# Layernorm: three banks for centred values and one for variances, odd pairs copied by VectorE, a one-element root first on ScalarE

**Trace summary.** One profiled execution on the slowest core, in us unless ns is written; L12 is line 12 of the kernel. 1 busy time (PEld: TensorE's weight loads), 2 busy tenths in 40 slices (PEclk: granted clock), 3 DMA queues, 4 the chain that ended last, 5 costly groups with the idle time before them and its releaser, 6 DMA issues. The chain is left out here.

```text
span 2236.2 us, 43671 instructions
## 1 busy us (share of the span) xinstructions
PE 1638.7 (73%) x14668; PEld 1125.0 (50%) x14668; DVE 1607.0 (72%) x4097; ACT 1358.2 (61%) x3357; POOL 676.3 (30%) x1047
## 2 busy tenths in 40 slices
PE   3679987997645555655567698576666699999985
PEld 1478873444522222222234464465555478888853
DVE  5546656997679888988846554799999546656644
ACT  1247764453059999999971202189999556666640
POOL 2145544443130000000013221266666323333322
PEclk8789998997579999999997756889999889999995
DMA  5000011000000000000000000000000000000001
GB/s 149 1 11 15 15 37 65 29 29 1 1 6 1 1 1 1 1 1 1 1 1 0 0 0 0 2 11 10 9 10 10 1 1 1 1 1 1 1 1 42
DMA packets 28992, 26.40 MB, mean 12 GB/s; under 512 B 11170, under 2 KB 23120, under 8 KB 28672
## 3 DMA queue, kind: packets, MB, share of 16 engines
q1 hardware_dynamic: 27360, 22.26, 3.4%
q0 software_dynamic: 864, 1.43, 0.2%
q10 hardware_dynamic: 576, 0.26, 0.0%
HBM read 16.96 MB, written 2.34 MB: 9 GB/s over the span
## 5 line engine op out<-in xcount | busy, mean ns | idle before, releaser
L1408 PE MATMUL f_sum_ps<-f_value,f_cols 128*32 128x282 f32 x4096 | 271.0, 406 | 232.3 <-ACT f_value L1424 214.9
L1408 PEld LDWEIGHTS f_sum_ps<-f_value,f_cols 128*32 128x32 f32 x4096 | 121.6, 110 | 381.7 <-ACT f_value L1424 266.6
L1424 ACT ACTIVATE f_value<-f_sin_at 128x4512 f32<-128x4512 int16 x64 | 252.7, 3948 | 8.5 <-DVE f_sin_at L1463 8.5
L1424 ACT ACTIVATE f_value<-f_cos_at 128x4512 f32<-128x4512 int16 x64 | 252.6, 3948 | 0.0
L1455 DVE TENSOR_SCALAR f_angle<-normed,f_scale,f_shift 128x2256 int16<-128x2256 f32 x128 | 180.1, 1449 | 0.0
L787 PE MATMUL f_s_ps<-f_k_all,f_qbd 128*128 128x141 f32 x576 | 97.3, 308 | 96.9 <-ACT f_prob L864 87.4
L1896 POOL TENSOR_TENSOR a_prob<-a_prob,a_rinv 128x384 f32<-128x384 f32 x96 | 79.5, 828 | 247.8 <-DVE a_rinv L2065 247.8
L1371 POOL TENSOR_TENSOR h<-h,normed 128x1128 f32<-128x1128 f32 x2 | 5.1, 2570 | 490.4 <-ACT normed L1428 490.4
L2018 ACT ACTIVATE a_prob<-a_s_ps,a_negmax 128x141 f32<-128x141 f32 x288 | 105.3, 375 | 76.0 <-DVE a_negmax L2053 73.8
L787 PEld LDWEIGHTS f_s_ps<-f_k_all,f_qbd 128*128 128x128 f32 x576 | 78.0, 197 | 119.5 <-ACT f_prob L864 70.6
L1463 DVE TENSOR_SCALAR f_sin_at<-f_angle 128x4512 int16<-128x4512 int16 x64 | 85.4, 1335 | 42.9 <-ACT f_value L1424 42.6
(11 more groups left out here) (363 smaller groups left out, 4499.1 us busy)
## 6 DMA issues: line engine op xcount, KB each, us to landing
m_share<-expert_share SPq DMA_DIRECT2D x8, 512.0 KB, 7.6
m_w<-in_m_w SPq DMA_DIRECT2D x16, 256.0 KB, 2.8
f_qbd<-f_q_all SPq DMA_DIRECT2D x256, 8.8 KB, 1.8
a_qbd<-a_q_all SPq DMA_DIRECT2D x128, 17.6 KB, 1.9
out_h<-h SPq DMA_DIRECT2D x4, 564.0 KB, 4.3
tok_x<-in_x SPq DMA_DIRECT2D x4, 512.0 KB, 12.9
h<-in_txt POOLq DMA_DIRECT2D x1, 1232.0 KB, 12.3
w_f_we<-in_f_we SPq DMA_DIRECT2D x1, 1024.0 KB
```

The costliest lines, as they stand in the source:

```text
L1408: mm = pe.matmul(sum_ps[j % 2][q][32 * p:32 * (p + 1), 0:N], cols[:, j, r, cs], value[a % 3][:, i, t0:t0 + N], start=(r == 0 and cs == 1), ...
L1424: act.activation(value[a % 3][:], at[k % 2][:], ACT.Sin, bias=-math.pi, scale=STEP).then_inc(value_made, 1)
```

**Old kernel.**

| | before |
|---|---|
| time, median of 3 runs | 2233.33 us (2232.2 to 2236.32) |
| profiled execution: its own time | 2237.93 us |
| profiled execution: span of the trace | 2236.2 us |
| mean granted TensorE clock | 0.891 |
| busy, share of the span: TensorE | 1638.7 us, 73% |
| VectorE | 1607.0 us, 72% |
| ScalarE | 1358.2 us, 61% |
| GpSimd | 676.3 us, 30% |

**Computes.**

```python
def _layernorm(x, axis=-1, eps=1e-05):
    m = jnp.mean(x, axis=axis, keepdims=True)
    v = jnp.var(x, axis=axis, keepdims=True)
    return (x - m) / jnp.sqrt(v + eps)

h = h + _L0_attn_ref(_layernorm(h, axis=-1), ...)
h = h + _L0_ffn_ref(_layernorm(h, axis=-1), ...)
...
h = h + _L3_ffn_ref(_layernorm(h, axis=-1), ...)
```

**Patch.** The two banks for centred values become three, and the two for variances become one. ScalarE squares and copies only the even pairs; VectorE copies the odd ones, units 0 and 1 ahead of its first reciprocal, unit u+2 between the reciprocal and the scaling of unit u. The counter of centred pairs is split in two, one for each engine that copies, and the scaling waits for both. ScalarE's first instruction in each call is a root of one element a partition, whose result nobody reads.

```diff
-    PAIRS = 4
+    PAIRS, BANKS = 4, 3
...
-        cent_ps = [ps(f"cent{s}", [P, 512]) for s in range(2)]
-        var_ps = [ps(f"var{s}", [P, 512]) for s in range(2)]
+        first = sb("first", [P, 1])
+        cent_ps = [ps(f"cent{s}", [P, 512]) for s in range(BANKS)]
+        var_ps = ps("var", [P, 512])
...
             def _(pe):
                 def means(u):
                     for k in range(PAIRS):
                         n = PAIRS * u + k
-                        if n >= 2:
-                            pe.wait_ge(cent_made, pair0 + n - 1)
-                        if n >= 2 and k % 2 == 0:
-                            pe.wait_ge(sq_act, 2 * unit0 + n // 2)
-                        pe.matmul(cent_ps[k % 2][:, 0:N], core.centre[:], of_pair(pair(u, k)),
+                        if n >= BANKS:
+                            pe.wait_ge((cent_act, cent_ve)[(n - BANKS) % 2], half0 + (n - BANKS) // 2 + 1)
+                        pe.matmul(cent_ps[n % BANKS][:, 0:N], core.centre[:], of_pair(pair(u, k)),
...
                 def variances(u):
...
-                    if u >= 2:
-                        pe.wait_ge(std_made, unit0 + u - 1)
+                    if u:
+                        pe.wait_ge(std_made, unit0 + u)
...
             def _(pool):
...
-                        pool.wait_ge(cent_made, pair0 + PAIRS * u + k + 1)
+                        pool.wait_ge(cent_ve, half0 + 2 * u + k // 2 + 1)
...
             def _(act):
                 def centre(u):
-                    for k in range(PAIRS):
-                        act.wait_ge(mean_made, pair0 + PAIRS * u + k + 1)
-                        if k % 2 == 0:
-                            if u >= 2:
-                                act.wait_ge(var_made, unit0 + u - 1)
-                            act.activation(sq[u % 2][:, k], cent_ps[k % 2][:, 0:N], ACT.Square).then_inc(sq_act, 1)
-                        act.activation(cent[u][:, k], cent_ps[k % 2][:, 0:N], ACT.Copy).then_inc(cent_made, 1)
+                    for k in range(0, PAIRS, 2):
+                        n = PAIRS * u + k
+                        act.wait_ge(mean_made, pair0 + n + 1)
+                        if u >= 2:
+                            act.wait_ge(var_made, unit0 + u - 1)
+                        act.activation(sq[u % 2][:, k], cent_ps[n % BANKS][:, 0:N], ACT.Square).then_inc(sq_act, 1)
+                        act.activation(cent[u][:, k], cent_ps[n % BANKS][:, 0:N], ACT.Copy).then_inc(cent_act, 1)
...
+                act.activation(first[:], core.eps[:], ACT.Sqrt)
                 for u in range(UNITS):
                     centre(u)
                     if u:
...
             def _(ve):
+                def centre(u):
+                    for k in range(1, PAIRS, 2):
+                        n = PAIRS * u + k
+                        ve.wait_ge(mean_made, pair0 + n + 1)
+                        ve.tensor_copy(cent[u][:, k], cent_ps[n % BANKS][:, 0:N]).then_inc(cent_ve, 1)
...
                 def scale(u):
                     ve.wait_ge(spread_made, unit0 + u + 1)
+                    ve.wait_ge(cent_act, half0 + 2 * (u + 1))
+                    ve.wait_ge(cent_ve, half0 + 2 * (u + 1))
...
+                centre(0)
+                if UNITS > 1:
+                    centre(1)
                 for u in range(UNITS):
                     reciprocal(u)
-                    ve.wait_ge(cent_made, pair0 + PAIRS * (u + 1))
+                    if u + 2 < UNITS:
+                        centre(u + 2)
                     scale(u)
```

More of the change, by code:

```diff
@@ L298, in layernorm @@
         std = [sb(f"std{u}", [P, N]) for u in range(UNITS)]
-        cent_ps = [ps(f"cent{s}", [P, 512]) for s in range(2)]
-        var_ps = [ps(f"var{s}", [P, 512]) for s in range(2)]
+        first = sb("first", [P, 1])
+        cent_ps = [ps(f"cent{s}", [P, 512]) for s in range(BANKS)]
+        var_ps = ps("var", [P, 512])
         rstd_ps = [ps(f"rstd{k}", [P, 512]) for k in range(PAIRS)]
-        mean_made, cent_made, sq_act, sq_pool, var_made, std_made, rstd_made, spread_made, normed_made = core.norm_sems
+        mean_made, cent_act, cent_ve, sq_act, sq_pool, var_made, std_made, rstd_made, spread_made, normed_made = core.norm_sems
         unit0 = core.norms
-        pair0 = PAIRS * unit0
+        pair0, half0 = PAIRS * unit0, PAIRS // 2 * unit0
         core.norms += UNITS
@@ L315, in means @@
                         n = PAIRS * u + k
-                        if n >= 2:
-                            pe.wait_ge(cent_made, pair0 + n - 1)
-                        if n >= 2 and k % 2 == 0:
-                            pe.wait_ge(sq_act, 2 * unit0 + n // 2)
-                        pe.matmul(cent_ps[k % 2][:, 0:N], core.centre[:], of_pair(pair(u, k)),
+                        if n >= BANKS:
+                            pe.wait_ge((cent_act, cent_ve)[(n - BANKS) % 2], half0 + (n - BANKS) // 2 + 1)
+                        pe.matmul(cent_ps[n % BANKS][:, 0:N], core.centre[:], of_pair(pair(u, k)),
                                   start=True, stop=True).then_inc(mean_made, 1)
                 def variances(u):
-                    pe.wait_ge(sq_act, 2 * (unit0 + u + 1))
-                    pe.wait_ge(sq_pool, 2 * (unit0 + u + 1))
-                    if u >= 2:
-                        pe.wait_ge(std_made, unit0 + u - 1)
+                    pe.wait_ge(sq_act, half0 + 2 * (u + 1))
+                    pe.wait_ge(sq_pool, half0 + 2 * (u + 1))
+                    if u:
+                        pe.wait_ge(std_made, unit0 + u)
                     for k in range(PAIRS):
-                        mm = pe.matmul(var_ps[u % 2][k * ROWS:(k + 1) * ROWS, 0:N], core.mean_mat[:, 0:ROWS], sq[u % 2][:, k],
+                        mm = pe.matmul(var_ps[k * ROWS:(k + 1) * ROWS, 0:N], core.mean_mat[:, 0:ROWS], sq[u % 2][:, k],
                                        start=True, stop=True)
@@ L363, in centre @@
                 def centre(u):
-                    for k in range(PAIRS):
-                        act.wait_ge(mean_made, pair0 + PAIRS * u + k + 1)
-                        if k % 2 == 0:
-                            if u >= 2:
-                                act.wait_ge(var_made, unit0 + u - 1)
-                            act.activation(sq[u % 2][:, k], cent_ps[k % 2][:, 0:N], ACT.Square).then_inc(sq_act, 1)
-                        act.activation(cent[u][:, k], cent_ps[k % 2][:, 0:N], ACT.Copy).then_inc(cent_made, 1)
+                    for k in range(0, PAIRS, 2):
[5 more added lines that the diff above has]
+                        act.activation(cent[u][:, k], cent_ps[n % BANKS][:, 0:N], ACT.Copy).then_inc(cent_act, 1)
                 def root(u):
                     act.wait_ge(var_made, unit0 + u + 1)
-                    act.activation(std[u][:], var_ps[u % 2][:, 0:N], ACT.Sqrt, bias=core.eps[:, 0:1]).then_inc(std_made, 1)
+                    act.activation(std[u][:], var_ps[:, 0:N], ACT.Sqrt, bias=core.eps[:, 0:1]).then_inc(std_made, 1)
+                act.activation(first[:], core.eps[:], ACT.Sqrt)
                 for u in range(UNITS):
@@ L2205, in build @@
         core.norm_sems = [core.keep(nc.semaphore("ln_" + n)) for n in
-                          ("mean_made", "cent_made", "sq_act", "sq_pool", "var_made", "std_made", "rstd_made", "spread_made", "normed_made")]
+                          ("mean_made", "cent_act", "cent_ve", "sq_act", "sq_pool", "var_made", "std_made", "rstd_made", "spread_made", "normed_made")]
         core.h = ctx.enter_context(nc.sbuf_tensor("h", [P, TOKPAD], F32))
```

**After the run.** New time over old: 0.9935, so faster.

| | before | after |
|---|---|---|
| time, median of 5 runs | 2233.33 us (2229.54 to 2236.6) | 2219.14 us (2218.33 to 2219.58) |
| ratio, with its 95% interval | | 0.9935 (0.9921 to 0.995) |
| profiled execution: its own time | 2237.93 us | 2218.88 us |
| profiled execution: span of the trace | 2236.2 us | 2217.1 us |
| mean granted TensorE clock | 0.891 | 0.896 |

The change took 14.2 us off the median; the forecast was 14.8. VectorE works 22 us more than before and ScalarE 16 us less, and the kernel is faster all the same: in layernorm the waits set the time.

The account below looks back on a forecast made before the run. Layernorm's own chain, lead-in plus VectorE's loop, was taken to bound its eight calls: 2.0 us for each of seven full calls and 1.4 for the short one, 15.4 us, less some 0.7 for copies, giving 2218.5 us, range 2209 to 2227.

Parts of the forecast that it names:

- The load on the path of a full call: Layernorm lead-in: nearly all of ScalarE's 1.28 us table load lies on the path; the new first instruction moves it into a wait.
- TensorE without pauses: Layernorm lead-in: with three banks, emptied by two engines, TensorE should make the centred pairs without pauses; sixteen matmuls take 6.2 us.
- The lead-in of a full call: Up to the first reciprocal: 9.25 us becomes 7.5, gaining 1.75, up to 2.3; 2.0 taken for each of seven calls.
- The call of one unit: The layernorm call with a single unit: put down as gaining 1.4 us.
- The loop of units: VectorE's reciprocal, spread and scaling, 4.31 us a unit: should stay as is; copies just fit, allowed some 0.7 us in all.

**Why the prediction was right in sum and off in three terms.**

The main cause, outright: in each full call of layernorm two waits stood ahead of the first reciprocal, and both went. ScalarE's load of its function table, 1.28 us, stood between the variances and the root; with the new first root it runs beside the first centred pair, and the time from the variances to the reciprocal fell from 2.46 to 1.28 us a call, 8.2 us over seven calls. TensorE paused for a free bank while it made the first eight pairs; with the third bank it does not in six of the seven calls, and the time up to the variances fell from 7.20 to 6.00 us a call, 8.4 us. Adding the first root alone to the kernel before took 7.2 us off the time (2232.04 to 2224.85); the full change without it still took 11.0 us off (to 2221.04). In the layernorm calls of the profiled executions the two parts add up: 8.4 us less with the first root alone, 10.4 us less with the rest of the change alone, 19.1 us less with both. In the medians they do not (7.2 and 11.0 against 14.2), and the traces show why such totals need not: the stages between the calls, where nothing was changed, took 1905.66 to 1912.06 us in the seven kernels. The load itself is worth less once the third bank is there: ScalarE is then done earlier, and 0.84 us of the load is exposed a call, not 1.18.

**The load on the path of a full call** was read rightly. It showed in the profile before as a load that began as the variances ended. In the kernel before it ran from 1765.42 to 1766.70, between these two rows of ScalarE (timeline):

```profile
1764.71 0.70 ACT L370 ACTIVATE a_ln_cent<-a_ln_cent_ps 128x282 f32<-128x282 f32 x2
...
1766.72 0.50 ACT L374 ACTIVATE a_ln_std<-a_ln_var_ps,eps 128x282 f32<-128x282 f32 x1
```

The load began 0.01 us after ScalarE's last copy ended, and the root 0.02 us after the load. The root ended 0.52 us after the load; the 0.55 us that the prediction gave for that reach to the start of the reciprocal. The Trainium skill, in "ScalarE: Activation LUTs", section "What ACT_TABLE_LOAD costs", gives the load as about 1283 ns and adds a drain of about 1380 ns to each switch. All eight loads here took 1283 ns, but no drain stands beside this one; the measurement decides, and what went was 1.2 us a call, not 2.66.

**TensorE without pauses** was right, by another way than the diff suggests. The prediction took three banks emptied by two engines as one thing. With three banks and all copies left on ScalarE the kernel took 2219.07 us, the same; with VectorE's copies and two banks 2236.08 us. VectorE's copies are not needed, and they do harm without the third bank: the spread of the first two units then comes after a pair of matmuls that waits for VectorE's copy, and a unit takes 5.22 us instead of 4.24.

**The lead-in of a full call** was put at 2.0 us shorter, between 1.75 and 2.3; on average it was 2.37 us shorter in the profiled pair, and that it came so near is partly luck. The sum was made for one call: sixteen matmuls in 6.2 us and a lead-in of 7.5 us. In that call the matmuls took 6.96 us, with a granted clock of 0.64 in the lead-in where it had been 0.83 before, and the lead-in went from 9.25 to 8.16 us, a gain of 1.1. The other six gained 1.9 to 3.4 us, the most in the last call, which was through its lead-in in 6.06 us with the clock at 1.00. There sixteen matmuls took 1.67 + 2.75 = 4.42 us of TensorE's time, 0.28 us each; the prediction had taken 0.305 us for the fast ones, from a row of four. So the sum had the fast matmuls too dear and the slow stretch too short, and the two miss in opposite directions.

**The call of one unit** is a step that failed: 1.4 us was put down as its gain, and its lead-in went from 6.83 to 7.22 us. The load was never on its path. In the kernel before (timeline):

```profile
528.62 1.28 ACT L374 ACT_TABLE_LOAD   x1
528.68 0.66 POOL L359 TENSOR_TENSOR a_ln_sq<-a_ln_cent 128x282 f32<-128x282 f32 x1 [1.79 <-ACT a_ln_cent L370]
...
529.49 1.17 PE L329 MATMUL a_ln_var_ps<-a_ln_sq,mean_mat 128*32 128x282 f32 x8 [1.32 <-POOL a_ln_sq L359]
530.71 0.50 ACT L374 ACTIVATE a_ln_std<-a_ln_var_ps,eps 128x282 f32<-128x282 f32 x1 [0.80 <-PE a_ln_var_ps L329]
```

With one unit the variances wait for GpSimd's square of the last pair; the load ends at 529.90, the variances at 530.66. A full call has a second unit to centre between those, so its load comes later. What was left was the clock: 0.58 in this lead-in before, 0.50 after, the lower of its two levels (1.2 GHz). TensorE's eight matmuls of centred values, without a pause now, took 4.10 us; before, they were done 3.76 us after the first began, with a pause of 0.31 us.

**The loop of units** is the second step that failed, in size and sign: copies were to cost some 0.7 us in all, and the 29 units took 2.8 us less (134.98 to 132.14). The copies fit into VectorE's wait for the spread, as forecast: two took 0.74 us of 0.95. The gain has nothing to do with them: with all copies on ScalarE the units took 4.24 us as well. The diff also moved the wait on the centred counter, which stood ahead of the wait on the spread, behind it; with the spread's wait put last again, the units of 4.23 and 4.88 us became 4.33 and 4.98; in the kernel before they took 4.30 and 4.95. At 0.07 us for each of 29 units this is 2.0 us of the 2.8. The rest is put down to units whose spread and variances fell into a faster or slower clock (the spread's eight matmuls took 0.76 us in some units and 1.32 in others); no run shows that part by itself.

**The sum.** Forecast 15.4 - 0.7 = 14.7 us; medians 14.2; profiled pair 19.1. By the trace the prediction left out some 2.6 us in the lead-ins and 3.5 us in the loop and had 1.8 us too much in the short call. That is some 4.4 us too little for the profiled pair. It met the median all the same because the profiled execution before is itself 4.6 us slower than the median of its kernel, from which the 14.7 us were taken off. So the two waits were read rightly, and the closeness of 2218.5 to 2219.14 is partly luck.

**Still open:** where the kernel before spends the 4.6 us by which its profiled execution is longer than its median, since no other execution of it has a trace. The single bank for variances was never run apart from the rest, so its own cost is not known.

**What to carry to other kernels.**

A table load is worth moving where nothing else ends after it: look for the load in the timeline, see which instruction ends last before the function's first use, and pull a dummy call of that function up to a place where ScalarE waits. A producer that alternates between two buffers, each emptied by another engine in two passes, can need a third buffer and not a second helper, as here; undo the two separately before keeping both. Where a change is worth less than some 6 us of 2,200, judge it by the rows of its own stage, since the other stages together differed by as much from kernel to kernel here.

**What the runs showed of the hardware that was not expected.**

- A change in layernorm alone moved the stages between its calls too. Kernels with the same work there took 1905.66 to 1912.06 us for it in their profiled executions. The stage behind the first call took 239.18 us at a granted clock of 0.94 in the kernel before and 236.24 us at 0.96 with the first root alone added; the one behind the fourth call took 517.87 to 517.90 us in all seven kernels. Two kernels with almost the same calls (190.33 and 190.37 us) took 1911.72 and 1911.38 us between them, which fits that the calls set the clock behind them; no run tests that by itself.
- The order of waits ahead of an instruction counts. With the wait that ends last in time placed first among three, VectorE began the scaling 0.10 us earlier than with it placed last (idle time 0.22 us against 0.32), although the other two counters had long been up. The Trainium skill ("Perfetto Trace Analysis", section "Identifying Dependency Chains") says that an instruction with several waits can have the additional ones as instructions of their own ahead of it; that fits, but these runs do not show how the two orders differ inside the queue.
- With TensorE's clock granted in full (1.00, 2.4 GHz, in the last call; TensorE had worked 3.28 us at a granted clock of 0.50 and then idled 0.7 us just before), the moved load limits in its turn. ScalarE's first square waits for it, and TensorE idles 0.44 us for the first free bank:

```profile
2143.61 1.67 PE L321 MATMUL f_ln_cent_ps<-h,centre 128*128 128x282 f32 x6 [0.73 <-PEq L1898]
...
2144.97 0.39 ACT L370 ACTIVATE f_ln_sq<-f_ln_cent_ps 128x282 f32<-128x282 f32 x1
...
2145.71 2.75 PE L321 MATMUL f_ln_cent_ps<-h,centre 128*128 128x282 f32 x10 [0.44 <-ACT f_ln_cent L371]
```
